# Graph attention: two of eight heads transposed in 32x32 blocks on VectorE and regrouped by transfers, and the product in two blocks per quad

## The edit

- Heads 0 and 4, units 0, 2, 8 and 10 of each pair, no longer go through TensorE's transposes and the ring. VectorE transposes their probabilities in 32x32 blocks into the new tile `turned_probs` (one instruction per unit). When both query tiles of the head are there, 16 transfers from SBUF to SBUF, 64 KB each, put the blocks into `probs_T` (`regroup`); the key and query order inside that part of `probs_T` differs, and the product reads it with a rearranged access.
- The product of a quad, eight key tiles, is issued in two blocks of four tiles each: quad 1 of the previous pair at steps 1 and 4, quad 0 at steps 9 and 13. Before, it was spread over seven steps per quad.
- ScalarE takes the "a" half of units 3, 6, 7, 9 and 14 (before: 0, 7 and 9). Per pair VectorE thus copies 7 ring banks where it copied 13, and ScalarE 17 where it copied 19.
- The ring's order is one list over the whole kernel.
- `x_hi` and `x_lo` have one buffer each for the later batches, and the wait before `x_hi` is written again is new; the first batch's second half has its own buffers in the part of SBUF that is reused later.

```diff
-PV_STEPS = {1: (0,), 2: (1,), 3: (2,), 4: (3, 4), 5: (5,), 6: (6,), 7: (7,)}
+TURNED_HEADS = (0, 4)
+PV_STEPS = {1: (0, 1, 2, 3), 4: (4, 5, 6, 7), 9: (0, 1, 2, 3), 13: (4, 5, 6, 7)}
...
+STATS_STEPS = (12, 13)
+SCALAR_TAKES_A = (3, 6, 7, 9, 14)
+
+
+def unit(j):
+
+
+    return 2 * (j // 4) + j % 2, (j % 4) // 2
+
+
+def turned(j):
+
+    return unit(j)[0] in TURNED_HEADS
...
-SCALAR_TAKES_A = (0, 7, 9)
...
+def bank_uses(g):
+
+    has_prev, has_cur, projecting = g > 0, g < PAIRS, g < PAIRS - PPB
+    order = []
+    for j in range(UNITS):
+        if has_cur and not turned(j):
+            order.append(("a", j))
+        if j == INV_STEP and has_prev:
+            order.append(("inv", 1))
+        if j == HALF + INV_STEP and has_cur:
+            order.append(("inv", 0))
+        if j - OUT_STEP in range(QT) and has_prev:
+            order.append(("out", j - OUT_STEP))
+        if j in PROJ_STEPS and projecting:
+            order.append(("proj", PROJ_STEPS.index(j)))
+        if has_cur and not turned(j):
+            order.append(("b", j))
+    return order
...
-        x_hi = [sb(f"x_hi{h}", [P, DC, TOK], F32R) for h in range(HALVES)]
-        x_lo = [sb(f"x_lo{h}", [P, DC, TOK], F32R) for h in range(HALVES)]
+        x_hi = sb("x_hi", [P, DC, TOK], F32R)
+        x_lo = sb("x_lo", [P, DC, TOK], F32R)
+        turned_probs = sb("turned_probs", [P, GROUPS, KT, QT, DK])
...
+            x_hi1 = sb("x_hi1", [P, DC, TOK], F32R, early)
+            x_lo1 = sb("x_lo1", [P, DC, TOK], F32R, early)
...
+            def regroup(g, head):
+
+                last = max(j for j in range(UNITS) if unit(j)[0] == head)
+                quad = head // QH
+                if g > 0:
+
+                    sp.wait_ge(pv_done, QUADS * (g - 1) + quad + 1)
+                sp.wait_ge(turned_ready, turned_units(g, last))
+                placed = probs_T[quad][:, head % QH].rearrange("p k q -> p (k q)").rearrange(
+                    "p (i n) -> p i n", i=GROUPS)
+                for i in range(GROUPS):
+                    for gr in range(GROUPS):
+                        sp.dma_start(placed[gr * DK:(gr + 1) * DK, i, :],
+                                     turned_probs[i * DK:(i + 1) * DK, gr].rearrange("p k t r -> p (k t r)")
+                                     ).then_inc(regrouped, 16)
...
                     load_k(0, b + 1)
+                regroup(g, 0)
...
                     store_projection(g, b, i, 1)
+                regroup(g, 4)
...
                 if kt == 0:
+                    for head in range(quad * QH, quad * QH + QH):
+                        if head in TURNED_HEADS:
+                            pe.wait_ge(regrouped, 16 * GROUPS * GROUPS * regroups(g, head))
...
                 for hh in range(QH):
+                    if quad * QH + hh in TURNED_HEADS:
+
+                        probs = probs_T[quad][:, hh].rearrange("p k q -> p (k q)").rearrange(
+                            "p (i k t r) -> p k t i r", i=GROUPS, k=KT, t=QT)[:, kt]
+                    else:
+                        probs = probs_T[quad][:, hh, kt, :]
                     mm = nc.tensor.matmul(attn[hh * DK:(hh + 1) * DK, 0:PAIR],
                                           v_sb[:, quad, kt, hh * DK:(hh + 1) * DK],
-                                          probs_T[quad][:, hh, kt, :], start=(kt == 0), stop=(kt == KT - 1))
+                                          probs, start=(kt == 0), stop=(kt == KT - 1))
...
+                    if has_cur and not turned(j):
+
                         pe.wait_ge(probs_ready, UNITS * g + j + 1)
-                        free(("a", j))
+                        ring_free(g, ("a", j))
                         transposes(g, j, 0)
...
-                    for kt in PV_STEPS.get(j % HALF, ()):
+                    for kt in PV_STEPS.get(j, ()):
...
+                if b > 0:
+
+                    act.wait_ge(proj_ready, OUTS * (HALVES * b + h))
+                nc.scalar.activation((x_hi1 if raw is x_raw1 else x_hi)[:], raw[:], ACT.Copy).then_inc(x_hi_ready, 1)
...
+                back_g, back_j = (g, j - LSLOTS) if j >= LSLOTS else (g - 1, j - LSLOTS + UNITS)
+                if back_g >= 0 and turned(back_j):
+
+                    dve.wait_ge(turned_ready, turned_units(back_g, back_j))
...
+            def turn(g, j):
+
+                head, t = unit(j)
+                dve.wait_ge(probs_ready, UNITS * g + j + 1)
+                if t == 0 and regroups(g, head) > 1:
+
+                    dve.wait_ge(regrouped, 16 * GROUPS * GROUPS * (regroups(g, head) - 1))
+                nc.vector.transpose(turned_probs[:, :, :, t, :].rearrange("p g k r -> p k g r"),
+                                    neg_logits[j % LSLOTS][:].rearrange("p (k g r) -> p k g r", k=KT, g=GROUPS)
+                                    ).then_inc(turned_ready, 1)
...
+                        if turned(j):
+                            turn(g, j)
```

More of the change, by code:

```diff
@@ L57 @@
 assert OUTS_PAIR * PPB == OUTS * HALVES
[L62 to L72, removed]
 STATS_STEPS = (12, 13)
-assert len(USES) % RING == 0 and (USES.index(("out", 1)) - USES.index(("out", 0))) == RING
-SCALAR_TAKES_A = (0, 7, 9)
+SCALAR_TAKES_A = (3, 6, 7, 9, 14)
@@ L79, in unit @@
 def unit(j):
     return 2 * (j // 4) + j % 2, (j % 4) // 2
[L85 to L100, removed]
+def turned(j):
+    return unit(j)[0] in TURNED_HEADS
+RING = 3
@@ new lines, in evacuator, with evacuated @@
+def evacuator(item):
+    return "vector" if item[0] == "a" and item[1] not in SCALAR_TAKES_A else "scalar"
+RING_ORDER = [(g, item) for g in range(PAIRS + 1) for item in bank_uses(g)]
+PLACE = {entry: n for n, entry in enumerate(RING_ORDER)}
+EVACS = {"vector": [0], "scalar": [0]}
+for _g, _item in RING_ORDER:
+    for _engine, _counts in EVACS.items():
+        _counts.append(_counts[-1] + (_item[0] in "ab" and evacuator(_item) == _engine))
+def evacuated(g, item, engine):
+    return EVACS[engine][PLACE[g, item] + 1]
@@ L103, in graph_attention, with bank_of @@
+def bank_of(g, item):
+    return PLACE[g, item] % RING
 def graph_attention(nc, x, xT, adj, wqT, wkT, wvT, woT, bq, bk, bv, bo, gamma, beta, out):
@@ L202, in graph_attention @@
         scalar_evac = sem("scalar_evac")
+        turned_ready = sem("turned_ready")
+        regrouped = sem("regrouped")
         inv_ready = sem("inv_ready")
@@ L222, in over_pairs, with regroups, straight_units, turned_units @@
             body(PAIRS, B, 0, True, False, False, False)
+        def regroups(g, head):
+            return len(TURNED_HEADS) * g + TURNED_HEADS.index(head) + 1
+        def straight_units(g, j):
+            return (UNITS - QT * len(TURNED_HEADS)) * g + sum(not turned(x) for x in range(j + 1))
+        def turned_units(g, j):
+            return QT * len(TURNED_HEADS) * g + sum(turned(x) for x in range(j + 1))
         block = ctx.enter_context(nc.Block())
@@ L394, in _, with channel_projection, value_projection @@
         def _(pe):
-            def channel_projection(bank, h, o):
+            def channel_projection(bank, hi, lo, o):
                 w, m = o // 2, o % DC
                 terms = [(wp, xp, c) for c in range(DC)
-                         for wp, xp in ((w_hi, x_hi), (w_hi, x_lo), (w_lo, x_hi))]
+                         for wp, xp in ((w_hi, hi), (w_hi, lo), (w_lo, hi))]
                 for s, (wp, xp, c) in enumerate(terms):
-                    mm = nc.tensor.matmul(bank, wp[w][:, c, m * P:(m + 1) * P], xp[h][:, c, :],
+                    mm = nc.tensor.matmul(bank, wp[w][:, c, m * P:(m + 1) * P], xp[:, c, :],
                                           start=(s == 0), stop=(s == len(terms) - 1))
                 mm.then_inc(proj_ready, 1)
-            def value_projection(bank, h, o):
+            def value_projection(bank, hi, lo, o):
                 for half in range(2):
@@ L410, in value_projection @@
                     terms = [(xp, wp, c) for c in range(DC)
-                             for xp, wp in ((x_hi, w_hi), (x_lo, w_hi), (x_hi, w_lo))]
+                             for xp, wp in ((hi, w_hi), (lo, w_hi), (hi, w_lo))]
                     for s, (xp, wp, c) in enumerate(terms):
                         mm = nc.tensor.matmul(bank[:, half * D:(half + 1) * D],
-                                              xp[h][:, c, t * P:(t + 1) * P], wp[2][:, c, :],
+                                              xp[:, c, t * P:(t + 1) * P], wp[2][:, c, :],
                                               start=(s == 0), stop=(s == len(terms) - 1))
                 mm.then_inc(proj_ready, 1)
+            first_x = ((x_hi, x_lo), (x_hi1, x_lo1))
             for h in range(HALVES):
@@ L429, in _ @@
                         pe.wait_ge(proj_done, o + 1)
-                    channel_projection(proj[:, o, :], h, o)
+                    channel_projection(proj[:, o, :], *first_x[h], o)
             pe.wait_ge(w_hi_ready, 3)
@@ L437, in _ @@
                         pe.wait_ge(proj_done, 8 + o - 3)
```

(74 more changed lines are left out.)

## The program it belongs to

```python
def reference(x, adj, Wq, bq, Wk, bk, Wv, bv, Wo, bo, gamma, beta):
    b, n, d = x.shape                      # 8, 1024, 256; H = 8 heads of DK = 32
    q = (x @ Wq.T + bq).reshape(b, n, H, DK).transpose(0, 2, 1, 3)
    k = (x @ Wk.T + bk).reshape(b, n, H, DK).transpose(0, 2, 1, 3)
    v = (x @ Wv.T + bv).reshape(b, n, H, DK).transpose(0, 2, 1, 3)
    logits = jnp.einsum('bhqd,bhkd->bhqk', q, k) / np.sqrt(DK)
    logits = logits + jnp.log(jnp.clip(adj, ADJ_MIN, None))[:, None, :, :]
    attn = jax.nn.softmax(logits, axis=-1)
    out = jnp.einsum('bhqk,bhkd->bhqd', attn, v)
    out = out.transpose(0, 2, 1, 3).reshape(b, n, d)
    out = out @ Wo.T + bo
    return _layer_norm(x + out, gamma, beta)
```

## Where the time went without the edit

| | before |
|---|---|
| time, median of 3 (lowest to highest) | 1295.81 us (1295.53 to 1296.1) |
| the profiled execution's own time | 1295.61 us |
| its span in the profile | 1293.8 us |
| TensorE matmuls busy | 1258.2 us (97%) |
| TensorE weight loads busy | 881.2 us (68%) |
| VectorE busy | 1033.0 us (80%) |
| ScalarE busy | 1056.8 us (82%) |
| GpSimd busy | 433.1 us (33%) |
| share of TensorE in the chain that ended last | 94% |
| queue 1 of the DMA engines | 175.68 MB, 46.1% of 16 engines' span |

### Profiler output for the unedited kernel

How to read it: one execution, slowest core, us unless ns; L and a number is a source line. 1 busy time by engine, 2 the same in 40 slices (tenths; PEclk the granted TensorE clock), 3 DMA queues, 4 the chain that set the end, 5 groups by cost and what they waited for, 6 DMA issues and landing times.

```text
span 1293.8 us, 26904 instructions
## 1 busy us (share of the span) xinstructions
PE 1258.2 (97%) x10368; PEld 881.2 (68%) x10368; DVE 1033.0 (80%) x1876; ACT 1056.8 (82%) x1844; POOL 433.1 (33%) x359
## 2 busy tenths in 40 slices
PE   5899999999999999999999999999999999999996
PEld 5667677666767667667676776767677676666663
DVE  4788888888787888878888788888878888788883
ACT  3788888888888888888888888888888888888983
POOL 1223123443233442243442234432334422334424
PEclk9799999999999999999999999999999999999999
DMA  8833384334742367423663327543366333742210
GB/s 269 235 105 116 112 200 155 115 106 146 209 144 82 123 165 201 132 96 110 183 193 123 107 94 203 163 133 118 101 178 188 115 107 117 194 123 81 83 34 25
DMA packets 119741, 177.39 MB, mean 137 GB/s; under 512 B 10560, under 2 KB 82752, under 8 KB 119616
## 3 DMA queue, kind: packets, MB, share of 16 engines
q1 hardware_dynamic: 119616, 175.68, 46.1%
HBM read 126.36 MB, written 49.28 MB: 136 GB/s over the span
## 4 chain that ended last, share of the span: by engine, by line
PE 94%; DVE 2%; DMA 1%; ACT 1%; SPq 1%; POOL 0%; issue 0%; POOLq 0%; ACTq 0%; DVEq 0%
PE ring L495 37%; PE attn L515 22%; PE score L459 18%; PE ring L402 7%; PE ring L534 5%; PE ring L413 3%; PE ring L525 2%; DVE proj_out L724 1%; ACT proj_out L622 1%; PE proj L402 1%; DMA k_stack<-k_parts 1%; DMA k_parts<-k_out 0%; DMA x_raw<-xT 0%; SPq L252 0%; DVE neg_logits L752 0%
## 5 line engine op out<-in xcount | busy, mean ns | idle before, releaser
L495 PE MATMUL ring<-ident,neg_logits 128*128 128x128 f32 x4096 | 627.0, 277 | 5.8 <-DVE proj_out L724 4.6
L752 DVE CUSTOM_DVE_ANT_0 neg_logits<-score,log_adj 128x1024 f32<-128x1024 f32 x512 | 620.6, 1214 | 10.0 <-PE score L459 8.9
L639 ACT ACTIVATE neg_logits<-neg_logits,neg_max 128x1024 f32<-128x1024 f32 x512 | 591.8, 1156 | 36.4 <-DVE neg_max L752 28.4
L495 PEld LDWEIGHTS ring<-ident,neg_logits 128*128 128x128 f32 x4096 | 483.7, 141 | 202.2 <-issue 70.8
L690 ACT COPY probs_T<-ring 128x512 f32<-128x512 f32 x608 | 344.7, 585 | 116.3 <-PE ring L495 108.6
L807 DVE COPY probs_T<-ring 128x512 f32<-128x512 f32 x416 | 287.3, 691 | 160.5 <-PE ring L495 152.2
L459 PE MATMUL score<-k_stack,q_stack 128*128 128x512 f32 x1024 | 366.4, 439 | 10.1 <-DMA q_stack<-q_parts 8.3
L515 PE MATMUL attn<-probs_T,v_sb 128*32 128x256 f32 x4096 | 312.9, 389 | 0.7 <-ACT probs_T L690 0.7
L853 POOL TENSOR_SCALAR adj_in<-adj_in 128x1024 f32<-128x1024 f32 x64 | 177.2, 2783 | 42.3 <-DMA adj_in<-adj 42.3
L892 POOL TENSOR_TENSOR x_bo<-x_bo,bo_row 128x512 f32<-128x512 f32 x32 | 41.0, 1280 | 411.7 <-DMA x_bo<-x 411.7
L459 PEld LDWEIGHTS score<-k_stack,q_stack 128*128 128x128 f32 x1024 | 155.7, 192 | 13.2 <-issue 8.9
(11 more groups left out here) (56 smaller groups left out, 757.7 us busy)
## 6 DMA issues: line engine op xcount, KB each, us to landing
adj_in<-adj SPq DMA_DIRECT2D x64, 512.0 KB, 4.5
k_stack<-k_parts SPq DMA_DIRECT2D x128, 256.0 KB, 5.1
q_stack<-q_parts SPq DMA_DIRECT2D x256, 128.0 KB, 2.9
k_parts<-proj_out SPq DMA_DIRECT2D x28, 512.0 KB, 2.7
q_parts<-proj_out SPq DMA_DIRECT2D x28, 512.0 KB, 2.7
x_raw<-xT SPq DMA_DIRECT2D x16, 512.0 KB, 4.2
x_bo<-x SPq DMA_DIRECT2D x32, 256.0 KB, 2.9
out<-normed SPq DMA_DIRECT2D x32, 256.0 KB, 2.9
```

The source lines that it names most:

```text
L495: mm = nc.tensor.transpose(bank[:, k * P:(k + 1) * P], neg_logits[j % LSLOTS][:, kt * P:(kt + 1) * P], ident[:])
L639: nc.scalar.activation(neg_logits[j % LSLOTS][:], neg_logits[j % LSLOTS][:], ACT.Exp, bias=neg_max[j % LSLOTS][:], scale=-1.0, accum_out=r ...
L752: nc.vector.tensor_tensor_reduce(neg_logits[j % LSLOTS][:], score[j % 2][:], log_adj[t][:], -1.0, NEVER, ALU.add, ALU.min, neg_max[j % LSL ...
```

## Forecast, written ahead of the run

TensorE was taken as the bound, busy all 39 us per pair; 3.5 plus 2.9 us saved make 6.4, but with three engines near 32.5 and waits a pair takes about 35, saving 128 us: 1168 us, range 1110 to 1235.

## Timing with the edit

Slower: a run takes 5.0% more time than it did.

| | before | after |
|---|---|---|
| time, median (lowest to highest) | 1295.67 us (1295.13 to 1296.1) | 1360.53 us (1357.57 to 1362.76) |
| ratio to before, 95% interval | | 1.0499 (1.0479 to 1.052): slower |
| span in the profile | 1293.8 us | 1358.6 us |
| TensorE matmuls busy | 1258.2 us (97%) | 1125.1 us (83%) |
| VectorE busy | 1033.0 us (80%) | 1043.1 us (77%) |

The work moved much as the change says: TensorE has 133 us less, ScalarE 41 us less, VectorE 10 us more. These are lines of part 5 of the page of after; L870 and L738 answer to the copies of the earlier trace rows, L804 to its logits, and L818 is the new transpose.

The account below looks back on a forecast made before the run.

Parts of the forecast that it names:

- the sentence on the transfers: On DMA: 2 MB regrouping per pair meets share 0.75 at a batch's end; costs a few us per batch, sign unchanged.
- The strongest way to slower: VectorE's strided-output transpose at a third of the rate, 3.6 us: VectorE 42 us per pair, about 1400 us; slower 0.12.
- the 1.2 us assumed: VectorE's new 32x32 transpose of 1,024 columns, estimated from the 1,214 ns of the same width.
- The gain: Whole kernel: a pair takes about 35 us instead of 39, times 32 pairs, 128 us.
- The sum: TensorE: 6.4 us of 39 saved per pair, 205 us over 32 pairs; waits then leave about 35 per pair.
- the two heads' transposes: TensorE: four of 16 units per pair lose eight transposes, two groups of four at 0.44 us: 3.5 us saved.
- fewer visits to the product: TensorE: visits fall from 14 to 4 per pair, saving 2.9 us per pair.
- 77 back for waits: Three engines feeding each other through score and ring banks: expected waits of some 2 to 3 us per pair.
- The visit's price: TensorE's product: a further key tile costs 0.43 us and a visit 0.29 us on top.
- The loads of the other two: VectorE 0.7 us more, about 33 per pair; ScalarE loses two copies of 585 ns, to 31.2 us.
- three engines end close together: After the change TensorE, VectorE and ScalarE all stand near 32.5 us per pair.

## Afterwards

### Why the prediction was wrong

The forecast was 1168 us, faster; measured 1360.53 us, 5.0% slower.

**The main cause: SyncE's queue.** The change gives one in-order queue 32 more transfers per pair, and sixteen of them hold it for 10 us, 0.63 us each. Its issue time went from 23% to 75% of the span, and at a batch's end it was never free for 40 us. With all of the change but the transfers the kernel took 1233.4 us, so the transfers cost 127 us. With the transfers put back but unread it took 1349.4 us: 116 of the 127 us come without any engine waiting for the regrouped data. With a quarter of their bytes, and the data still waited for, it took 1352.0 us: bytes are 8.6 us. With five issues per head in place of sixteen, through HBM and with twice the bytes, it took 1336.8 us, 24 us less. Two things were not tried: the same transfers issued from another engine's queue, and the loads of the next batch put ahead of the regrouping. Either would test the hold by itself.

**The step of the prediction that failed** is the sentence on the transfers. It counted 2 MB per pair against a DMA share of 0.75, gave them "a few us per batch" and said that this does not turn the sign; they cost 127 us in 8 batches, 16 us per batch. It priced the bytes and the data's own lateness and left out the issues. The numbers were in the trace of before: the timeline of SyncE's queue has 1.90 us for four loads of q, 0.48 us each. At that rate 32 issues are 15 us of a pair of 35. The strongest way to slower was also sought in the wrong place, in a VectorE transpose of 3.6 us; it takes 1,240 ns, beside the 1.2 us assumed.

**How the queue's time becomes TensorE's.** At the start of a batch the queue comes late to `x_raw`, the input of the next half batch. In the run without transfers it is issued 10 us after the first scores of the batch's first pair and lands 5 us later, and ScalarE comes to it at 17.4 us. In the changed kernel it is issued at 15 to 17 us and lands 8 to 10 us later. ScalarE and VectorE split it at a fixed step, in order, and both stand until it is there: up to 7.3 us and 8.6 us at a time. TensorE gets no ring bank back and stops, and its granted clock was 0.50 in the 4 us behind one such stop. The mean clock is 0.962, against 0.990 without the transfers, and matmuls were busy 1125 us against 1097. At a batch's end the regrouped data itself comes late too: the queue stands up to 8.7 us for a store of q to land, then issues for 10 us, and VectorE, which may not overwrite `turned_probs` before, waits 56.6 us in 24 waits. That these waits stand in for one another is seen where the data was not read: VectorE's was gone, and ScalarE's for `x_raw` rose from 58.6 to 96.0 us.

**The gain was also put at twice what is there.** Without the transfers the change would have given 63 us, not 128. The sum cut 205 us from TensorE's busy time, 112 for the two heads' transposes and 93 for fewer visits to the product, and gave 77 back for waits. Measured without the transfers, the transposes with the rest of the change took 94 us off the busy time and the blocks 67, 161 in all, and the time outside busy grew by 99. So 44 us of the cut and 22 us of waits are the 66 by which the gain was too large. The visit's price was read from the chain of waits, but matmuls of different groups overlap: with blocks alone, transposes and product lost 83 us in sum, TensorE's busy time 52, and the kernel 8.7; with the two heads off TensorE the blocks gave 12.6. With blocks alone TensorE's share of the chain that ended last went from 94% to 59%, and VectorE and ScalarE, 79 and 81% busy, had 18 and 16%. That three ring banks are too few to bridge a block of 1.86 us is the likely reason; no run had more banks.

**What held.** The loads of the other two: ScalarE has 41 us less where 37 were forecast, and VectorE 10 us more where 0.7 us per pair (22 us) was; and that three engines end close together: in the run without transfers TensorE has 35%, VectorE 33% and ScalarE 17% of the chain that ended last.

The Trainium skill, page "Perfetto Trace Analysis", section "What 'DMA-bound' means", names this case: a sequencer whose track is solid with DMA slices, apart from busy DMA engines. The trace agrees on that. It adds that large descriptors are what matter there; in this kernel the size did not set the hold, 10.48 us for sixteen issues of 16 KB and 10.01 us for sixteen of 64 KB.

### What to carry to other kernels

Before adding transfers, sum what the issuing queue already spends on issues and count the new ones at the rate of its own timeline, then look at what stands behind them in program order: the cost falls on transfers that have nothing to do with the change. The busy share of the DMA engines' queue did not show it here (63%, and 49% with a quarter of the bytes, at nearly the same time), and moving fewer bytes, or using fewer issues with a wait in the same queue, gave back only 9 and 24 of 127 us. And a cut on the busiest engine was worth its length only while the engines next in the chain had slack step by step; with those at 80% mean load, 52 us less busy time gave 9 us less time.

### What the runs showed of the hardware

- One issue of an SBUF-to-SBUF transfer of 32 partitions, with the 0.04 us to the next, held SyncE's queue for 0.63 us (median), the same for 64 KB and 16 KB; the loads of q, also 32 partitions but from HBM, took 0.48 us each. The transfers of 64 KB and 16 KB landed 2.0 and 1.8 us after issue (medians).
- VectorE transposes 128x1024 fp32 in 32x32 blocks in 1,240 ns with the blocks written strided; writing straight into `probs_T` took 1,237 ns. The add with minimum over the same width takes 1,208 ns.
